# Attention: the values' product of two units in three pieces instead of four

**Profiler page.** The page is one execution under the profiler, slowest core; times in us unless marked ns, Lnnn a source line. Parts: engine busy times, 40 slices in busy tenths (PEclk is TensorE's granted clock), DMA queues, the critical chain, the costliest instruction groups (busy, mean ns, idle before and its releaser), DMA issues. The chain is left out here.

```text
span 4174.2 us, 83876 instructions
## 1 busy us (share of the span) xinstructions
PE 3934.6 (94%) x32776; PEld 1956.3 (47%) x32776; DVE 3397.1 (81%) x7135; ACT 2616.7 (63%) x2999; POOL 412.6 (10%) x292
## 2 busy tenths in 40 slices
PE   6799999999999999957999999999999997599998
PEld 4643333333333333545433333333333334588887
DVE  6699999999999996277999999999999953456664
ACT  2217777777777777521377777777777774344443
POOL 4500000000000000043000000000000000622222
PEclk8859999999999999977699999999999999599999
DMA  4461121032111100244012111111110014345552
GB/s 156 136 89 24 28 43 28 21 59 51 24 31 37 21 13 13 78 153 127 12 39 60 43 46 32 42 26 33 40 34 20 22 29 150 131 126 132 132 132 52
DMA packets 150330, 257.70 MB, mean 62 GB/s; under 512 B 22209, under 2 KB 77889, under 8 KB 149058
## 3 DMA queue, kind: packets, MB, share of 16 engines
q1 hardware_dynamic: 135938, 233.89, 22.3%
q0 software_dynamic: 14016, 18.62, 2.4%
HBM read 192.92 MB, written 80.61 MB: 66 GB/s over the span
## 5 line engine op out<-in xcount | busy, mean ns | idle before, releaser
L747 ACT ACTIVATE att_prob<-att_sT 128x1024 f32<-128x1024 f32 (+3 forms) x2304 | 2198.1, 954 | 839.8 <-PE att_sT L847 421.2
L773 DVE TENSOR_REDUCE att_part_max<-att_s_max 128x1 f32<-128x512 f32 x3584 | 2200.3, 685 | 54.5 <-PE att_s_max L832 44.9
L832 PE MATMUL att_s_max<-att_K,att_Q 48*128 48x512 f32 (+3 forms) x4608 | 1711.6, 452 | 45.6 <-DMA att_K<-k_dram 29.5
L847 PE MATMUL att_sT<-att_Q,att_K 50*128 50x512 f32 (+3 forms) x4608 | 1646.4, 432 | 0.0
L868 PE MATMUL att_o_acc<-att_prob,tok_b 128*17 128x256 f32 (+1 forms) x17408 | 1340.8, 380 | 1.1 <-ACT att_prob L747 1.1
L832 PEld LDWEIGHTS att_s_max<-att_K,att_Q 48*128 48x128 f32 x4608 | 735.0, 192 | 936.7 <-DVE att_part_max L773 605.9
L847 PEld LDWEIGHTS att_sT<-att_Q,att_K 50*128 50x128 f32 x4608 | 694.3, 185 | 122.3 <-issue 105.7
L868 PEld LDWEIGHTS att_o_acc<-att_prob,tok_b 128*17 128x17 f32 x17408 | 289.1, 95 | 684.1 <-issue 334.7
L770 DVE CUSTOM_DVE_ANT_0 att_masked_s<-att_s_max,mask_q 128x128 f32<-128x128 f32 (+3 forms) x1024 | 448.5, 487 | 88.9 <-PE att_s_max L832 70.4
L946 POOL COPY out_As<-tok_a 128x1024 f32 x16 | 17.6, 1108 | 3106.9 <-PEq L1019 3077.7
L1522 PE MATMUL moe_ps<-moe_YT,Wh 128*128 128x512 f32 x912 | 289.5, 399 | 2.4 <-DVE moe_YT L1423 2.4
(11 more groups left out here) (174 smaller groups left out, 2901.0 us busy)
## 6 DMA issues: line engine op xcount, KB each, us to landing
att_Q<-q_dram SPq DMA_DIRECT2D x384, 128.0 KB, 3.9
moe_raw<-w_all SPq DMA_DIRECT2D x102, 384.0 KB, 3.3
att_K<-k_dram SPq DMA_DIRECT2D x192, 128.0 KB, 4.2
sorted_dram<-pads SPq DMA_DIRECT2D x40, 528.0 KB, 5.1
q_dram<-qkv_parts SPq DMA_DIRECT2D x32, 512.0 KB, 3.3
moe_block_in<-sorted_dram SPq DMA_DIRECT2D x19, 528.0 KB, 5.7
k_dram<-qkv_parts SPq DMA_DIRECT2D x16, 512.0 KB, 2.8
att_K<-k_dram SPq DMA_DIRECT2D x192, 32.0 KB, 2.0
```

Of the source, the lines that this page charges most:

```text
L747: nc.scalar.activation(prob[:, u % 2, 2 * p:2 * p + 2, off:CHUNK], sT[p][:, :, off:CHUNK], ACT.Exp, scale=DH ** -0.5).then_inc(exp_done, 1)
L773: nc.vector.reduce_max(part_max[:, n % 2, h, j, b:b + 1], bank[i % BANKS][:, 0:w], AX.X).then_inc(item_taken, 1)
L832: nc.tensor.matmul(out[:, 0:w], Q[MAX_ROWS, n % QSLOTS, h, j * P:(j + 1) * P], K[MAX_ROWS, slot, kh(h), 0:w], start=True, stop=True).then_ ...
L847: mm = nc.tensor.matmul(sT[p][:, h % 2, off:CHUNK], K[SCORE_ROWS, slot, kh(h), at:at + P], Q[SCORE_ROWS, n % QSLOTS, h, off:CHUNK], start= ...
```

**Timings so far.**

- median of 3 runs: 4178.31 us (4172.14 to 4182.0)
- the profiled execution: its time, its span: 4175.99 us, 4174.2 us
- TensorE matmul busy: 3934.6 us, 94%
- VectorE busy: 3397.1 us, 81%
- ScalarE busy: 2616.7 us, 63%
- GpSimd busy: 412.6 us, 10%
- L832 maximum tiles, TensorE: 1711.6 us in 4608
- L847 scores, TensorE: 1646.4 us in 4608
- L868 values' product, TensorE: 1340.8 us in 17408
- L773 row maxima, VectorE: 2200.3 us in 3584
- L747 exponentials, ScalarE: 2198.1 us in 2304
- granted TensorE clock in the attention stages: 1.00 of full speed (450 to 1450 and 2150 to 3200 us)

**Task.**

```python
scores = jnp.einsum('bhqd,bhkd->bhqk', Qr, Kr) * DH ** (-0.5)
scores = jnp.where(causal[None, None], neg, scores)
pattern = jax.nn.softmax(scores, axis=-1)
heads = jnp.einsum('bhqk,bhkd->bhqd', pattern, Vh)
```

**Patch.** The products of two units, an even one and the odd one behind it, are laid end to end (1024 columns for two full units) and cut into three pieces of equal width. The first stands behind the third pair of the step whose `values` is the even unit, the second and third behind the second and fourth pair of the next step. For full units the pieces are columns 0 to 342 of the even unit; 342 to 512 of the even and 0 to 172 of the odd unit; 172 to 512 of the odd unit. The columns multiplied are the same.

```diff
--- before.py
+++ after.py
@@ -853,10 +853,9 @@
                                                           skip_group_check=True)
                             mm.then_inc(scores_ready, 1)
 
-                    def values(n, b, half):
+                    def values(n, b, first, last):
 
                         g, u, (kb, off) = chunks[n][0], unit0[n] + b, key_blocks[n][b]
-                        first, last = max(off, half * CHUNK // 2), (half + 1) * CHUNK // 2
                         if first >= last:
                             return
                         if first == off:
@@ -867,8 +866,18 @@
                             v = (g * GROUP + h if KH == GROUP else g) * VW
                             mm = nc.tensor.matmul(o_acc[32 * h:32 * h + VW, first:last], V[:, kb, v:v + VW], prob[:, u % 2, h, first:last],
                                                   start=b == 0, stop=True, skip_group_check=True)
-                        if half:
+                        if last == CHUNK:
                             mm.then_inc(pv_done, 1)
+
+                    def piece(n, b, third):
+
+                        even, odd = b - b % 2, b - b % 2 + 1
+                        offs = [key_blocks[n][even][1], key_blocks[n][odd][1]]
+                        wide = CHUNK - offs[0]
+                        size = -(-(wide + CHUNK - offs[1]) // 3)
+                        at = [min(third * size, wide + CHUNK - offs[1]), min((third + 1) * size, wide + CHUNK - offs[1])]
+                        values(n, even, offs[0] + min(at[0], wide), offs[0] + min(at[1], wide))
+                        values(n, odd, offs[1] + max(at[0] - wide, 0), offs[1] + max(at[1] - wide, 0))
 
                     def turn_o(i, n):
 
@@ -891,8 +900,10 @@
                                 max_tile(*tile)
                             if step.unit is not None:
                                 score(*step.unit, h)
-                            if step.values is not None and h % 2:
-                                values(*step.values, h // 2)
+                            if step.values is not None and step.values[1] % 2 == 0 and h == 2:
+                                piece(*step.values, 0)
+                            if step.values is not None and step.values[1] % 2 == 1 and h % 2:
+                                piece(*step.values, 1 + h // 2)
                         if step.output is not None:
                             turn_o(*step.output)
                         if step.rows is not None:
```

**Effect.** Slower: a run takes 2.9% more time than it did.

| | before | changed |
|---|---|---|
| median | 4178.49 us | 4297.41 us (4294.15 to 4300.97, 4 runs) |
| ratio | 1 | 1.0289, 95% interval 1.0273 to 1.0304 |
| span of the profiled execution | 4174.2 us | 4292.4 us |
| first to last exponential, first and second attention | 1444.8 and 1446.4 us | 1503.1 and 1502.5 us |

The change made the kernel slower by 119 us, and 114 of them lie between the first and the last exponential of the two attentions. These are lines of the page of the changed kernel; L867 is the values' product.

What follows compares the result with a forecast made beforehand. TensorE and VectorE were taken as level at 4.88 us for two full units, with a new ScalarE wait making 4.99: 370 x 0.13 = +48 us, less 11 us given back, +37 us. Predicted 4215 us, range 4160 to 4262.

Steps and rivals of the forecast that it cites:

- TensorE bounds the full units: Full attention units: TensorE and VectorE both need 2.44 us a unit, two units 4.88 us, so faster TensorE gains little.
- The new wait: Middle piece waits for exponentials of the odd unit's last scores: 1.49 to 1.55 us against 1.41 of TensorE work; +48 us.
- The size of that loop, 4.99 us: Two full units through ScalarE's wait: 1.52 + 0.42 + 0.66 + 0.70 + 0.99 + 0.70, 0.11 to 0.14 us more than before.
- The relief elsewhere: Some 80 pairs of units where nothing waits on ScalarE: the saved visit gives back 0.14 us each, 11 us.
- The diagonal was left out of the sum: Units on the diagonal: the sum counted only 448 pairs from the 896 units with no diagonal, and gave these no term.
- The middle visit may pay the fixed 0.14 us twice: Middle visit holds two products, one of each unit, so the 0.14 us TensorE could save in 4.88 may be lost.
- The strongest other outcome, 4155 us: Full units: exponentials arrive in time, odd part has no fixed cost, TensorE takes 4.74 us, VectorE holds 4.88; faster: chance 0.19.

**Why the forecast had the direction and missed the size.**

The forecast was 4215 us, 37 us slower, with 4262 us as its upper end; measured were 4297 us, 119 us slower. A pair is a maximum tile beside the score product of one head; a visit is what TensorE does of the values' product between two pairs, and the middle visit holds the last columns of the even unit and the first of the odd one. Point by point:

- **TensorE bounds the full units, 4.88 us for two, with VectorE as near.** Right: with VectorE's maxima halved the kernel before still takes 4.880 us for two full units, and VectorE's own eight full maxima take 4.87 us.
- **The new wait, for the exponentials of the odd unit, costs time.** Right, and it is the main cause of the measured outcome. The last pair of an odd unit now stands behind a piece of the values' product, and the exponentials of its last two heads are wanted three pairs and 170 columns later. That closes a loop through ScalarE: 1.64 us from the pair to the odd part's start, odd part 0.42, two pairs 0.67, last piece 0.69, three pairs 0.95, first piece 0.70, together 5.07 us, which is the measured median. With VectorE's maxima halved the loop stays at 5.06 us and TensorE stands still at the odd part, with 1.64 us again between the pair and its use. With the odd unit's part moved to the last visit and halved maxima it falls to 4.89 us.
- **The size of that loop, 4.99 us, was the first term that was mis-sized.** The forecast's 0.47 us from a pair to ScalarE's start was read at a pair that follows another pair. The pair in the loop stands behind a visit, and there it is 0.57 us (1076.84 to 1077.41): its matmul is recorded with 0.50 us instead of 0.39. With the release it is 1.64 us, not the 1.52 of the sum. Measured is +0.19 us for two units, where +0.13 was forecast; 342 pairs of units with whole tiles make +64.5 us of it.
- **The relief elsewhere did not come.** Some 80 pairs of units were to give back 0.14 us each, because narrow tiles cover the wait: -11 us. The 80 pairs with narrow tiles cost 5.9 us more. The median of 34 of them went from 4.91 to 5.07 us, so these are held by the same loop, and ten more went from 5.51 to 5.79; the 36 longest (6.162 to 6.029 us) got shorter.
- **The diagonal was left out of the sum, the largest miss.** The forecast put it at nothing, and with the diagonal's products as before and only the full units in three pieces the kernel took 4260.1 us: 37 us belong to it. The equal thirds of the 896 columns of a chunk's third and fourth unit leave the middle visit only 85 even columns as cover, so it lasts 1.01 us where 299 columns take 0.63: about 0.38 x 64 = 24 us. The traces agree: on these two units the changed kernel is 0.40 us a chunk slower than with the diagonal as before, on the first two only 0.16. No visit is saved there either: the diagonal of a chunk has six in both kernels. That the wait causes the 0.40 us is read from the trace; no run took it away on the diagonal alone.
- **The middle visit may pay the fixed 0.14 us twice.** It does so only in effect: two products in a row take 0.988 us and one of the same 512 columns 0.983 us. In the changed kernel the odd part starts afresh because it waits, and the loop holds 0.42 us for its 172 columns, fixed part included. It was the wait that had to be priced.
- **The strongest other outcome, 4155 us, needed exponentials in time.** Not met. The odd part's exponentials come too late. With that part moved to the last visit, and VectorE's maxima halved, the kernel took 4162.4 us, and the kernel before with the same halved maxima took 4125.3 us, so even there nothing was gained.

TensorE in order is what turns one late operand into a stall of everything behind it. In the changed kernel with halved maxima the bank that the next maximum tile needs was read by about 1076.23 (the first of three maxima starts at 1075.82, and one takes 0.41 us), so that tile waited for no bank; still its matmul went only at 1077.34, behind the product that had waited until 1076.92. The Trainium skill, in "TensorE: Matmul & The Clock Gate", section "The mechanism", says that matmuls keep strict program order in start and end; by that rule no later pair can fill the gap, and the trace agrees.

Two limits lay side by side. Moving only the odd part to the last visit, with VectorE's full maxima, gave 4275.9 us and 5.09 us for two full units, nearly the loss of the change. The wait in the middle was gone, but the last visit was then 0.98 us long, and VectorE, with three banks of 0.61 us work each, ran dry for 0.20 us behind it. In the changed kernel itself the third of three pairs also waits for a bank (0.49 us instead of 0.23 to 0.34). Whether VectorE and its banks alone would hold the changed kernel at 5.07 us too was not tried; with VectorE shortened the ScalarE loop alone holds 5.06. A third new wait changes nothing there: ScalarE's exponentials of the next even unit wait for a buffer that the middle visit frees, 128.7 us in all, and with halved maxima only 42.6 us at the same 5.06. The 0.07 us between full steps with and without maximum tiles (5.067 and 4.993) was not taken apart either.

**What to carry to other kernels.**

Before work of one engine is regrouped to save switches, follow every operand of the regrouped piece back to its making and count the engine's own work in between: here 1.41 us of cover (three pairs and 170 columns) stood against 1.64 us of way through ScalarE, where the old order had 1.55 us (three pairs and 256 columns) against 1.54 (0.47 + 1.02 + 0.05). Read a latency at an instruction in the same place as the one in the plan (behind a long visit, not behind a like neighbour), and repeat the sum for the short cases (here the diagonal, with 85 columns of cover instead of 170). A longer uninterrupted visit also has to be held against the work that the other engine has in stock: with the odd part in the last visit VectorE had three banks of 0.61 us, 1.83 us, but 1.94 us passed from the last tile that could be issued to the next maximum.

**What the runs showed of the hardware.**

- Two products on the same column groups directly behind each other cost no more than one of the same columns: 0.988 us for 172 + 340 and 0.983 us for 512. A visit is 0.344 us for 128 columns, 0.556 for 256, 0.70 for 342 and 0.98 for 512; a line through these, an estimate, has 0.14 us and 1.64 ns a column.
- From a pair's start to ScalarE's start it is 0.46 to 0.47 us when the pair follows another, and 0.57 us when it follows a visit (the median of 342). Three pairs in a row behind a visit took 0.95 us, not 3 x 0.33 us, as the third followed the second after 0.23 us.
